# Attention and mixture-of-experts kernel: values projected behind both score groups, an earlier first maximum, and sends by tile

**Profiler page.** How to read it: one execution, slowest core, us unless ns; L and a number is a source line. 1 busy time by engine, 2 the same in 40 slices (tenths; PEclk the granted TensorE clock), 3 DMA queues, 4 the chain that set the end, 5 groups by cost and what they waited for, 6 DMA issues and landing times.

```text
span 782.9 us, 15402 instructions
## 1 busy us (share of the span) xinstructions
PE 747.8 (96%) x5121; PEld 514.4 (66%) x5121; DVE 566.8 (72%) x1972; ACT 535.7 (68%) x1549; POOL 375.8 (48%) x682
## 2 busy tenths in 40 slices
PE   5899999999999999999999999999999999999963
PEld 3566676666666676667666676667666766667652
DVE  3677758887688758875888758875888678838655
ACT  5677757777577757775777757775777678845410
POOL 5477624555254624553454625462455435424664
PEclk9899999999999999999999999999999999999978
DMA  9996000000000000000000000000000352204301
GB/s 303 306 297 191 2 1 1 3 4 12 1 1 1 15 2 1 3 8 8 2 1 1 15 2 1 1 14 1 2 1 8 81 148 49 83 1 116 83 29 34
DMA packets 22654, 35.78 MB, mean 46 GB/s; under 512 B 2457, under 2 KB 13729, under 8 KB 22576
## 3 DMA queue, kind: packets, MB, share of 16 engines
q1 hardware_dynamic: 20816, 31.64, 14.2%
q0 software_dynamic: 1760, 3.17, 1.3%
HBM read 13.94 MB, written 21.31 MB: 45 GB/s over the span
## 4 chain that ended last, share of the span: by engine, by line
PE 88%; DVE 4%; POOL 3%; issue 2%; ACT 1%; DMA 0%; POOLq 0%; SPq 0%; DVEq 0%
PE bank L545 21%; PE bank L552 20%; PE bank L560 19%; PE bank L522 9%; PE bank L524 8%; PE bank L523 8%; POOL out L502 2%; DVE out_sb L1257 1%; PE bank L579 1%; POOL rstd L496 1%; PE bank L778 1%; PE bank L576 1%; DVE bank L1002 1%; PE bank L807 0%; DMA xT<-in_xT 0%
## 5 line engine op out<-in xcount | busy, mean ns | idle before, releaser
L438 POOL TENSOR_SCALAR probs<-probs,rsums 128x512 f32<-128x512 f32 (+3 forms) x512 | 264.3, 531 | 351.0 <-DVE rsums L1008 350.5
L854 ACT ACTIVATE probs<-bank,negmax 128x512 f32<-128x512 f32 (+3 forms) x512 | 266.0, 527 | 65.8 <-DVE negmax L1002 65.3
L1002 DVE CUSTOM_DVE_ANT_0 bank<-bank,mask 128x512 f32<-128x512 f32 (+3 forms) x512 | 243.1, 507 | 88.5 <-PE bank L545 88.4
L552 PE MATMUL bank<-ident,probs 128*128 128x128 f32 x1280 | 179.5, 279 | 1.7 <-POOL probs L438 1.0
L1016 DVE COPY pT<-bank 128x512 f32<-128x512 f32 (+1 forms) x192 | 123.8, 645 | 75.3 <-PE bank L552 75.3
L552 PEld LDWEIGHTS bank<-ident,probs 128*128 128x128 f32 x1280 | 142.2, 141 | 50.3 <-issue 26.0
L560 PE MATMUL bank<-pT,v_sb 128*64 128x512 f32 (+3 forms) x1024 | 152.0, 439 | 0.1
L860 ACT ACTIVATE pT<-bank 128x512 f32<-128x512 f32 (+2 forms) x192 | 94.3, 491 | 75.3 <-PE bank L552 72.3
L560 PEld LDWEIGHTS bank<-pT,v_sb 128*64 128x64 f32 x1024 | 68.1, 137 | 77.2 <-issue 59.2
L545 PE MATMUL bank<-k_hi,q_lo 64*128 64x512 f32 (+3 forms) x512 | 106.4, 412 | 0.8 <-ACT probs L854 0.8
L854 ACT ACTIVATION_READ_ACCUMULATOR probs<-bank,negmax 128x1 f32 x512 | 104.3, 204 | 0.0
(11 more groups left out here) (168 smaller groups left out, 986.1 us busy)
## 6 DMA issues: line engine op xcount, KB each, us to landing
sorted_rows<-fill SPq DMA_DIRECT2D x1, 16770.0 KB, 61.8
w_tile<-in_experts SPq DMA_DIRECT2D x31, 192.5 KB, 2.5
xs<-sorted_rows SPq DMA_DIRECT2D x31, 64.5 KB, 2.0
xT<-in_xT SPq DMA_DIRECT2D x1, 1792.0 KB, 10.3
w_all<-in_experts SPq DMA_DIRECT2D x1, 1540.0 KB, 6.7
wv_raw<-in_wvT SPq DMA_DIRECT2D x1, 512.0 KB, 4.7
wo_raw<-in_wo SPq DMA_DIRECT2D x1, 512.0 KB, 11.4
out<-out_last SPq DMA_DIRECT2D x2, 256.0 KB, 2.3
```

Source lines behind the costliest of these rows:

```text
L438: pool.tensor_scalar(rows, rows, rsums[:, par, i, h:h + 1], 1.0, ALU.mult, ALU.mult).then_inc(normed, 1)
L552: last = pe.transpose(t_bank[t_no][:, n * P:(n + 1) * P], probs[:, par, h, at:at + P], ident[:, :])
L854: act.activation(probs[:, par, h, rows_of(i)], s_bank[slot][h][:, 0:w], ACT.Exp, scale=-1.0, bias=negmax[:, par, i, h:h + 1], accum_out=su ...
L1002: dve.tensor_tensor_reduce(out=s, in0=s, in1=mask[:, S - w:S], scale=-1.0, scalar=-MASKED, op0=ALU.add, op1=ALU.min, accum_out=negmax[:, p ...
```

**Timings so far.**

| what | value |
|---|---|
| profiled execution: own time, span | 784.79 us, 782.9 us |
| TensorE (PE) busy | 747.8 us, 96% of the span |
| VectorE (DVE), ScalarE (ACT), GpSimd (POOL) busy | 72%, 68%, 48% |
| chain that ended last: PE, DVE, POOL | 88%, 4%, 3% |
| PE busy, and granted clock, 330 to 610 us | 279.75 of 280 us, 1.00 |
| PE busy, and granted clock, 735 to 783 us | 28.91 of 48 us, 0.82 |
| PE's longest wait in the tail | 6.5 us at line 803, for DVE's line 1280; ended at 750.77 us |

**Task.**

```python
q, k, v = (einsum('ntc,hdc->nhtd', x, w) for w in (w_q, w_k, w_v))
a = softmax(where(causal, -inf, einsum('nhtd,nhsd->nhts', q, k) / 8), axis=3)
x = layernorm(x + einsum('nhts,nhsd->nthd', a, v).reshape(n, t, -1) @ w_o)
idx = argmax(softmax(xf @ Wg + bg), axis=-1)
h = gelu(einsum('th,ehi->tei', xf, W1) + b1, approximate=False)
x = layernorm(x + take_along_axis(einsum('tei,eih->teh', h, W2) + b2, idx))
```

**Modification.** On TensorE, `top_scores` of the next step moves ahead of `next_values`. On VectorE, `mask_scores` of row tile 2, first head, moves ahead of `tiles_1`. In the tail each row tile is signalled and sent by itself, `last_rstd(0)`, `finish_last(0)` and `store_last(0)` move to other places, and the bias matmuls of the last batch wait for the first of the four steps of `finish_last(0)` instead of the fourth.

```diff
             def send_out(n):
-                pool.wait_ge(out_ready, n + 1)
                 for k in group_tiles(n):
+                    pool.wait_ge(out_ready, k + 1)
                     pool.indirect_dma_start(out, ...
...
             for n in range(GROUPS):
+                if n == 5:
+                    last_rstd(0)
                 second_rstd(n)
                 send_out(n)
-                if n == 5:
-                    last_rstd(0)
...
                 scores(par, 0, 1)
+                if after:
+                    top_scores(g + 1, p_next)
                 if has_values:
                     pe.wait_ge(k_split, g + 2)
                     next_values(b, p)
-                if after:
-                    top_scores(g + 1, p_next)
...
-                    pe.wait_ge(last_step, 4 * last)
+                    pe.wait_ge(last_step, last)
...
+                mask_scores(g, p, 2, 0)
                 if before:
                     tiles_1(g - 1)
-                mask_scores(g, p, 2, 0)
                 mask_scores(g, p, 2, 1)
...
                 for k in group_tiles(n):
-                    last = dve.tensor_scalar(out_sb[:, k, :], r2[:, k, :], aggr2[:, k, 0:1], rstd2[:, k:k + 1],
-                                             ALU.subtract, ALU.mult)
-                last.then_inc(out_ready, 1)
+                    dve.tensor_scalar(out_sb[:, k, :], r2[:, k, :], aggr2[:, k, 0:1], rstd2[:, k:k + 1],
+                                      ALU.subtract, ALU.mult).then_inc(out_ready, 1)
...
             for n in range(1, GROUPS + 1):
+                if n == 6:
+                    finish_last(0)
                 second_stats(n - 1)
...
-                if n == 6:
-                    finish_last(0)
...
+                if n == 6:
+                    store_last(0)
                 finish_rows(n - 1)
-                if n == 8:
-                    store_last(0)
```

**Forecast.** TensorE was taken as the bound through attention, with GpSimd's sends pacing the tail. 783.75 less 12.5 (attention) less 5.5 (tail) gave 765.75, rounded to 766 us, range 759 to 774.

**After the run.** Faster: a run takes 2.6% less time than it did.

The changed kernel takes 763.41 us, the median of four runs (762.13 to 763.92), against 783.35 us (781.77 to 783.94) for the kernel before in the same comparison. The ratio is 0.9743, with an interval of 0.9723 to 0.9762: faster, by 19.9 us.

What follows compares the result with a forecast made beforehand.

Steps and rivals of the forecast that it cites:

- Values between the score groups: TensorE's attention steps: values cost 1.04 us there, 0.78 us behind both groups; 0.26 us less in 60 steps, 15.6 us.
- The query projection waits: Attention steps: the projection needs the bank ScalarE empties in 0.59 us; a wait of some 0.05 us, 3 us in all.
- The feared case: Attention: ScalarE copies values late, 0.59 us exposed before each query projection; the kernel ends near 798 us; slower had chance 0.05.
- VectorE's earlier maximum: Attention: it delays the copy of row tile 1 slightly, but the weighing of values should still find it ready.
- sending by tile: Tail: GpSimd's sends start after the first row tile instead of all four; about 0.8 us for some five groups, 4 us.
- the moved steps of the last two batches: Tail: TensorE's 6.5 us wait at line 803 shrinks, but work is added before group 5; only 1.5 us more counted.

**Why the prediction came out right, and where its terms missed.**

The main cause of the outcome is the order on TensorE. In attention TensorE was the bound, and it still is: in the kernel after it is busy for 279.71 us of the 280 us from 330 to 610 us. Where it passed between matmuls over 64 rows (the scores) and matmuls over 128 rows (values, transposes) it lost time, about 0.12 us as the mean of two such passages, and the first weight load behind such a passage began only with its matmul. With the next step's scores of row tile 3 right behind those of row tile 0, a step has two passages fewer and is 0.24 us shorter. This move alone made the kernel 12.7 us faster (771.30 against 783.99 us). A matmul over 128 rows and 8 columns put between the two score groups cost 14.2 us more than the same matmul behind them (785.19 against 771.04 us). The Trainium skill states in TensorEngine Tiling (Array Packing), section Tiling Modes, Key Properties, that changing the tiling mode drains TensorE; these traces fit that, with 0.24 us per step for two passages. Whether the draining or the unhidden load is what takes the time was not separated.

Point by point:

- *Values between the score groups cost 1.04 us, behind them they would cost 0.78 us; 0.26 us saved per step, 15.6 us in all.* That the order has this price held. The forecast took it from two steps of the trace and named no cause; the runs give one, the two passages. The size was slightly off: in the trace after, the stretch from the last scores of row tile 0 to the transposes is 1.76 us, where a step without values had taken 0.94 us, so values cost 0.82 us. No run shows what the 0.04 us above the 0.78 us are. With 0.24 us in each of 59 steps, and nothing from the first step, where TensorE waits 3.5 us for other engines and had waited 3.4 us before, the trace gives 14.1 us.
- *The query projection waits some 0.05 us per step for ScalarE's copy of the values, 3 us in all.* This step failed. TensorE waited for the copy once, 0.3 us, in 60 steps. In the step looked at, ScalarE's copy ended at 409.69 us and the projection began at 409.74 us: the eight transposes cover the copy, with almost nothing to spare. The feared case, the whole copy of 0.59 us open ahead of each projection, did not come. The two errors partly cancelled: 12.5 us were forecast for attention, and 12.7 us measured for this move alone, 14.1 us by the traces of the whole change. That 12.5 and 12.7 lie so close is in part luck.
- *VectorE's earlier maximum changes little.* That held: with TensorE's order alone, attention ended within 0.4 us of the full change.
- *In the tail, sending by tile saves 0.8 us for each of five groups, 4 us, and the moved steps of the last two batches 1.5 us more.* Both terms were too small. The saving per group was right (0.77 us where GpSimd's wait fell from 1.96 to 1.19 us), the count was not: all eight groups gained, 5.9 us of waiting in all. And GpSimd's 1.98 us wait for the variance of group 6 went. Before, it had come behind TensorE's stall at line 803, the bias matmuls of the last batch, and a stretch at half clock after it; the stall fell from 6.5 to 0.4 us. Which of the moved steps did this was not run apart. The traces show 7.9 us; with the tail's part of the change alone the kernel took 777.28 us against 783.99 us, 6.7 us less.

So the 17.75 us that were forecast (783.75 - 766) became 19.9 us, mostly because the tail was undersized and the forecast wait did not come.

**What to carry to other kernels.**

Where TensorE is the bound and alternates between matmuls over 64 and over 128 rows, count the passages and put groups of one kind next to each other; a step of the same kernel that lacks one group shows the price before anything is built. Look at where weight loads start against their matmuls: a load that begins together with its matmul was not hidden, though TensorE's busy share says 96% either way. It marks a place to look at and proves no loss: in the step of the kernel after, the query projection's weight load begins with its matmul too, both at 409.74 us, behind matmuls over 128 rows and just after the copy it waits for, and the step loses nothing there. Where a queue of sends paces a tail, let each send wait for its own tile only: here this took 0.77 us from most of the groups.

**What the runs showed that was not expected.**

TensorE's granted clock fell in the tail although its stall had almost gone. A window of the kernel after (from and to, length, busy us of PE, PEld, DVE, ACT and POOL with their instructions, granted clock, share of the DMA engines, GB/s), and its TensorE rows there:

```profile
732.00:734.00 2.00, 2.00 (x11) 2.00 (x11) 1.93 (x11) 0.00 (x0) 1.70 (x2) 0.50 0.19 59
```

```profile
724.90 1.98 PE L778 MATMUL bank<-x1T_last,w_all 128*128 128x512 f32 x4 [0.40 <-ACT h_last L974]
...
729.82 1.15 PE L803 MATMUL bank<-b_sb,chosenT 8*128 8x128 f32 x8 [0.41 <-DVE r_last L1268]
730.90 3.43 PE L807 MATMUL bank<-w_all,h_last 128*128 128x128 f32 x16
```

Ahead of the fall TensorE had stood 0.40 us at 724.90 and 0.41 us at 729.82; then the clock was at half, 1.2 GHz, from 732 to 734 us, and the 16 matmuls at 730.90 took 3.43 us. With the tail's change alone the granted clock stayed at 1.00 here, and the same matmuls took 2.05 us:

```profile
743.05 1.16 PE L743 MATMUL bank<-xsT,w_tile 128*128 128x128 f32 x8
744.29 1.15 PE L803 MATMUL bank<-b_sb,chosenT 8*128 8x128 f32 x8
745.37 2.05 PE L807 MATMUL bank<-w_all,h_last 128*128 128x128 f32 x16
```

There it had stood 0.40 us at 739.71 as well, but only 0.08 us at line 803 (743.05 + 1.16 to 744.29). Whether this shorter wait made the difference was not tested, and it stays open. GpSimd's sends paced this stretch: the first send of group 5 waited 1.23 us at the lower clock and 1.24 us with the tail's change alone. So no time at the end can be put down to the clock.
